# A stencil's border strips: added and subtracted on GpSimd, then one corner matrix instead of two on TensorE

## The diff under test

GpSimd makes, for each sequence, one strip of p_b0 + X1 and one of p_b0 - X1, each 32 partitions by 256 columns, in the room of p_a0, as soon as VectorE has finished X1 (l0_in). The second waits for the first. TensorE waits for both (halo_ok) and multiplies each by the corner of lapT: two border products for a sequence instead of four. The new step has slots of its own in GpSimd's order: 4 and 19 (0.75 and 13.75 in the first pair).

```diff
+      "halo": (4, 19)                       # AT
+      "halo": (0.75, 13.75)                 # AT_FIRST
...
+        halo = [t[:, 0, :] for t in p_a0]
...
+                for b in seqs("halo", j, n):
+                    pool.wait_ge(l0_in, 2 * j + b + 1)
+                    for m, op in ((1, ALU.add), (0, ALU.subtract)):
+                        far = slice(0, HALO) if m else slice(P - HALO, P)
+                        nc.gpsimd.tensor_tensor(halo[b][far, :], p_b0[b][far, m, :], X1[b][far, m, :], op).then_inc(halo_ok, 1)
+                        pool.wait_ge(halo_ok, 2 * (2 * j + b) + 2 - m)
                 for b in seqs("res1", j, n):
...
                     for m, mat, x in ((0, gradT, X1), (0, lapT, p_b0), (1, gradT, X1)):
                         pe.matmul(GF[b][:, m, :], mat[:, m, m * P:(m + 1) * P], x[b][:, m, :],
                                   start=(m == 0 and mat is gradT), stop=False)
-                    for mat, x in ((gradT, X1), (lapT, p_b0)):
-                        for m in range(2):
-                            near, far = (slice(P - HALO, P), slice(0, HALO))[::1 - 2 * m]
-                            pe.matmul(GF[b][near, m, :], mat[far, 1 - m, m * P + near.start:m * P + near.stop],
-                                      x[b][far, 1 - m, :], start=False, stop=False)
+                    pe.wait_ge(halo_ok, 2 * (2 * j + b) + 2)
+                    for m in range(2):
+                        near, far = (slice(P - HALO, P), slice(0, HALO))[::1 - 2 * m]
+                        pe.matmul(GF[b][near, m, :], lapT[far, 1 - m, m * P + near.start:m * P + near.stop],
+                                  halo[b][far, :], start=False, stop=False)
                     pe.matmul(GF[b][:, 1, :], lapT[:, 1, P:2 * P], p_b0[b][:, 1, :],
                               start=False, stop=True).then_inc(l0_mm, 1)
```

More of the change, by code:

```diff
@@ L78 @@
       "out": (35, 51.25), "store": (36.75, 57.5), "prods_p": (0.5, 18.75), "prods": (0.75, 14), "diffs": (2, 16.5),
[1 row of a table removed]
+      "edges": (2.75, 16.75), "halo": (4, 19), "l0": (4.75, 18.75), "x1": (4.75, 18.25), "relu": (5.25, 18.75),
       "x1_turn": (6.25, 21.5), "x1T": (6.75, 20), "res1": (13, 20.75), "down": (8.5, 21.75), "hid": (8.25, 20.75),
@@ L92 @@
             "x4": (28, 46.75), "s_fill": (4.25, 4.25), "s_bq": (7.75, 7.75), "s_w2": (34.25, 34.25),
-            "prods_p": (0.25, 7), "prods": (5.5, 6), "diffs": (5.5, 13), "edges": (5.5, 13.25), "l0": (3.25, 19.5),
+            "prods_p": (0.25, 7), "prods": (5.5, 6), "diffs": (5.5, 13), "edges": (5.5, 13.25), "halo": (0.75, 13.75), "l0": (3.25, 19.5),
             "x1": (5.75, 18.25), "relu": (3, 11.5), "x1_turn": (3.75, 21), "x1T": (3.75, 13), "res1": (5.75, 21.75),
@@ L294, in adapter_to_attention_kernel @@
         bias_loaded = [sem(f"bias_loaded{n}") for n in range(RING)]
-        prods = sem("prods")
+        prods, halo_ok = sem("prods"), sem("halo_ok")
         l0_in, l0_mm, x1_pre, x1_ok, x1_tr, x1T_ok = (
```

## The computation

```python
def _L0_cond_ref(f, A_grid, B_grid, dt):
    Af = A_grid[None] * f[:, None]
    Bf = B_grid[None] * f[:, None]
    gradv_Af = _grad(Af[:, 0], 1) + _grad(Af[:, 1], 2)
    gradvv_Bf = _grad2(Bf[:, 0], 1) + _grad2(Bf[:, 1], 2) + _grad(_grad(Bf[:, 2], 2), 1) + _grad(_grad(Bf[:, 2], 1), 2)
    df = -gradv_Af + gradvv_Bf * 0.5
    return jnp.maximum(f + df * dt[:, None, None], 0.0)
```

## Baseline

| | before |
|---|---|
| median of 3 runs | 933.13 us |
| profiled execution, span | 929.6 us |
| TensorE (PE) busy | 856.0 us, 92% |
| VectorE (DVE) busy | 742.4 us, 80% |
| ScalarE (ACT) busy | 727.5 us, 78% |
| GpSimd (POOL) busy | 237.6 us, 26% |
| chain of work that ended last | PE 58%, ACT 19%, DVE 7%, issue 3% |
| 388 to 492 us, one pair in the middle (104.0 us) | PE 100.4 us busy, DVE 90.4, ACT 90.2, POOL 29.6 |

### Its profile

One profiled execution on the slowest core, in us unless ns is written; L12 is line 12 of the kernel. 1 busy time (PEld: TensorE's weight loads), 2 busy tenths in 40 slices (PEclk: granted clock), 3 DMA queues, 4 the chain that ended last, 5 costly groups with the idle time before them and its releaser, 6 DMA issues.

```text
span 929.6 us, 18071 instructions
## 1 busy us (share of the span) xinstructions
PE 856.0 (92%) x5630; PEld 659.5 (71%) x5715; DVE 742.4 (80%) x2377; ACT 727.5 (78%) x1897; POOL 237.6 (26%) x236
## 2 busy tenths in 40 slices
PE   7775878999999999999999999999999999999987
PEld 6454656777777777777777777777777777777766
DVE  8556888898898898898898898898897898866542
ACT  1122978979898888979898888979898888988763
POOL 2232123224123323223123323223123323120000
PEclk9777899999999999999999999999999999999999
DMA  9813644554447363654447363554447363555400
GB/s 258 250 50 101 188 136 138 154 162 138 132 131 187 98 168 105 168 160 136 133 131 188 98 170 104 169 161 132 136 131 188 98 170 102 158 161 167 140 12 23
DMA packets 133081, 130.88 MB, mean 141 GB/s; under 512 B 18265, under 2 KB 123481, under 8 KB 132969
## 3 DMA queue, kind: packets, MB, share of 16 engines
q1 hardware_dynamic: 101616, 112.02, 42.9%
q10 hardware_dynamic: 31370, 17.71, 6.9%
HBM read 112.61 MB, written 17.07 MB: 140 GB/s over the span
## 4 chain that ended last, share of the span: by engine, by line
PE 58%; ACT 19%; DVE 7%; issue 3%; POOL 0%; ACTq 0%; DVEq 0%
PE ff_ps L1340 11%; PE ff_ps L1321 8%; PE PT_ps L1376 8%; ACT Pr L1073 5%; PE G L1144 5%; PE G L1136 5%; PE scores_ps L1361 4%; PE ctx_ps L1398 3%; ACT L1073 3%; DVE bias L931 2%; PE scores_ps L1358 2%; PE ff_ps L1307 2%; ACT tanh L1055 2%; ACT ffT L1059 2%; ACT PT L1086 2%
## 5 line engine op out<-in xcount | busy, mean ns | idle before, releaser
L1073 ACT ACTIVATE Pr<-bias,nmax 128x256 f32<-128x256 f32 x512 | 255.7, 506 | 35.0 <-DVE nmax L931 34.5
L931 DVE CUSTOM_DVE_ANT_0 bias<-scores_ps,bias 128x256 f32<-128x256 f32 x512 | 194.0, 420 | 48.1 <-PE scores_ps L1361 27.9
L1086 ACT ACTIVATE PT<-PT_ps 128x512 f32<-128x512 f32 x256 | 152.2, 595 | 51.8 <-PE PT_ps L1376 47.1
L1376 PE MATMUL PT_ps<-ident,Pr 128*128 128x128 f32 x1024 | 155.6, 274 | 8.0 <-ACT Pr L1073 8.0
L560 POOL TENSOR_TENSOR rstd<-var,half_neg 128x2 f32<-128x2 f32 (+1 forms) x64 | 43.2, 674 | 387.6 <-DVE var L684 252.4
L1376 PEld LDWEIGHTS PT_ps<-ident,Pr 128*128 128x128 f32 x1024 | 119.6, 140 | 16.8 <-ACT Pr L1073 13.2
L1321 PE MATMUL ff_ps<-ctxT,w 128*128 128x256 f32 x480 | 117.2, 387 | 12.8 <-ACT ffT L1059 10.7
L1340 PE MATMUL ff_ps<-w,ffT 128*128 128x256 f32 x480 | 113.1, 381 | 0.2 <-DVE ffT L908 0.2
L1321 PEld LDWEIGHTS ff_ps<-ctxT,w 128*128 128x128 f32 x480 | 86.3, 190 | 32.5 <-ACT ffT L1059 16.2
L1361 PE MATMUL scores_ps<-k_stack,q_stack 96*128 96x256 bf16 x512 | 98.7, 273 | 7.3 <-issue 2.1
L1073 ACT ACTIVATION_READ_ACCUMULATOR Pr<-bias,nmax 128x1 f32 x512 | 100.5, 196 | 0.0
(11 more groups left out here) (216 smaller groups left out, 1637.2 us busy)
## 6 DMA issues: line engine op xcount, KB each, us to landing
bias<-in_fside_Bx16xSxS_dram SPq DMA_DIRECT2D x256, 256.0 KB, 3.2
part_dram<-front ACTq DMA_DIRECT2D x32, 384.0 KB, 2.8
q_stack<-part_dram SPq DMA_DIRECT2D x32, 192.0 KB, 3.2
k_stack<-part_dram SPq DMA_DIRECT2D x32, 192.0 KB, 3.9
F<-in_x_dram SPq DMA_DIRECT2D x16, 256.0 KB, 3.7
ada<-rows_dram SPq DMA_DIRECT2D x16, 256.0 KB, 5.3
q_stack<-part_dram SPq DMA_DIRECT2D x32, 128.0 KB, 3.2
k_stack<-part_dram SPq DMA_DIRECT2D x32, 128.0 KB, 3.8
```

Source lines behind the costliest of these rows:

```text
L931: nc.vector.tensor_tensor_reduce(out=t, in0=SP_[:, n % 2, q * S:(q + 1) * S], in1=t, scale=-1.0, scalar=BIG, op0=ALU.add, op1=ALU.min, acc ...
L1073: ins = nc.scalar.activation(Pr[:, n % PR, q, :], bias[:, n // CH % RING, 2 * (n % CH) + q, :], ACT.Exp, bias=nmax[:, n, q:q + 1], scale=-1.0,
L1086: nc.scalar.activation(PT[:, m % BATCH, :, :].rearrange("p c q -> p (c q)"), TP[:, m % 2, :], ACT.Identity).then_inc(pt_ok, 1)
L1376: ins = pe.transpose(TP[:, m % 2, c * S + q * P:c * S + (q + 1) * P], Pr[:, m % PR, q, c * P:(c + 1) * P], ident[:, :])
```

## Timing with the edit

Change in run time: -0.45%.

The changed kernel took 930.31 us (median of 7 runs, 926.96 to 932.63), the kernel before 933.13 us in the same set. The ratio over all executions is 0.9955, 95% interval 0.9935 to 0.9974: faster, by 0.26 to 0.65%. It compares the means, which lie 4.1 us apart, where the medians lie 2.8 us apart. Single executions of one kernel lie up to 7.5 us apart, so a single profile says nothing on the total; it says a lot about each stage.

The account below looks back on a forecast made before the run. TensorE was taken to bound the kernel, busy 100.4 of 104.0 us of a middle pair. Savings of 8 x 0.49, 7 x 0.2 and 0.85 make 6.2 us; two thirds, 4 us, gave 929.2 us, range 926.2 to 932.8.

Parts of the forecast that it names:

- its sum: Whole kernel: 8 x 0.49, 7 x 0.2 and 0.85 make 6.2 us that TensorE gives back.
- discount of a third: Whole kernel: two thirds of 6.2 us counted, 4 us, since a faster TensorE only waits where ScalarE and VectorE hold the chain.
- Four of eight border instructions go, 0.49 us a sequence: Each sequence's border products on TensorE: eight hold it 0.98 us, and removing four saves 0.49 us.
- In the first sequence, at the lower clock, 0.85 us: Very first sequence, at a lower granted clock: removing the second four border instructions saves TensorE nearer 0.85 us.
- The second sequence of a pair keeps its 0.49 us: Second sequence of each pair: GpSimd is idle 15.41 us, the strips fit in, and the 0.49 us is kept.
- The first sequence of a pair keeps 0.2 us: First sequence of a pair: strips delay GpSimd's copy, TensorE's transposes are held 0.2 to 0.3 us, about 0.2 us kept.

## Review

### Why the prediction was right, and where its steps were not

The forecast was 929.2 us and faster by about 0.4%; 930.31 us and 0.45% (0.26 to 0.65%) came. The number held, but its sum put the gain in the wrong place, and that it held was partly luck.

**Main cause.** The gain comes from the first of eight pairs, where the pipeline fills and TensorE runs in part at the lower granted clock. With the change in the first pair alone the kernel took 930.48 us, a ratio of 0.9958 (0.9941 to 0.9974), as much as the whole change (0.9955); with the change in the seven later pairs alone it took 933.83 us, 1.000 (0.9986 to 1.0014). So some 4 us (2.4 to 5.5) go in the first pair and at most 1.3 us in the others. The sum had 1.3 us for the first pair and 4.8 us for the others before its discount of a third; one was too small and the other too large, and the errors nearly cancelled.

**"Four of eight border instructions go, 0.49 us a sequence."** Nearly right: at full clock the border products hold TensorE 0.98 us a sequence before and 0.55 us after, 0.43 us less.

**"In the first sequence, at the lower clock, 0.85 us."** Right where the clock stays low: of two kernels that differ there, VectorE waits 6.15 us for the sum with four products and 5.30 us with two, both at half the full clock (1.2 of 2.4 GHz). In the profile of the kernel before, full clock came back during these products, and the wait was 5.43 us, only 0.13 us longer than after the change.

**"The second sequence of a pair keeps its 0.49 us."** Nearly right. In a middle pair GpSimd is idle 14 us ahead of those strips and nothing waits for them. With the change in the second sequences alone each middle pair was 0.39 us shorter.

**"The first sequence of a pair keeps 0.2 us."** Wrong; this is the term that failed. The strips took 0.72 us each, close to the 0.65 us forecast, and 1.53 us together against 1.4. But GpSimd's copy of 1/sum (the reciprocals of the attention's row sums), with the handing over between the instructions, came 1.17 us late and not 0.84 us; TensorE's transposes, which wait for it, came 0.65 us late and not 0.2 to 0.3. TensorE gets back 0.43 us at the products, so such a sequence loses 0.2 us. Together a middle pair won 0.12, 0.22 and 0.19 us in three profiles with all its strips, which is what 0.39 us less that loss leaves, where 0.69 us was in the sum before the discount for other engines; for seven pairs that is 0.8 to 1.5 us, not 4.8, or 3.2 with the discount. No kernel tested the discount by itself.

**Not in the sum: the start is worth more than one wait.** The strips stand in GpSimd's order ahead of its zeroing of V, and wait for VectorE. So the zeroing moved from 9.7 us to 24.8 us, away from a row of small VectorE operations that lead to the first stencil. In the kernel before, one of these took 1.41 us beside the zeroing; with the zeroing alone put late it took 0.16 us, the first stencil's input was ready 1.27 us earlier, and the ratio was 0.9991 (0.9979 to 1.0003). With the change whole but the zeroing early, the ratio was 0.9966 (0.995 to 0.9982). The Trainium skill, "GPSIMD Engine Reference", section "Key points", says that GpSimd shares its SBUF interfaces with VectorE, in contention with VectorE instructions in a 2-port performance mode or with two SBUF inputs. The traces agree that GpSimd holds VectorE up: 1.41 us against 0.16 us for the same 128x16 operation. It has one input, and the traces don't show whether it ran in such a mode.

**Open.** 1.27 and 0.85 us make 2.1 us, and less where the clock rises early; the first pair's gain is 3.9 us (2.4 to 5.5) by the ratio and 2.7 us by the medians (933.20 to 930.48). The rest isn't traced to an instruction. All kernels need the same time, within 0.4 us, from the thirteenth copy of 1/sum (near 775 us) to the end, so it arises earlier. The stretch from the first stencil's sum (near 29 us) to the first copy of 1/sum (near 148 us) took 119.0 us in the profile before, 116.0 and 122.2 us in two profiles of the same changed kernel, and in all of them the granted clock moves between its two levels there. So single profiles can't place 2 us in it. The clock itself is a rival for part of the gain: of one kernel's executions the faster ones had more of it (924.37 us at a mean of 0.980, 931.88 us at 0.968, both with the change). Straight lines through each kernel's executions, read at a mean clock of 0.970, put the kernel with the first pair alone 2.8 us ahead of the kernel before (931.1 to 933.9 us); this is an estimate, and whether the change gives the start more full clock or happened to meet it is not shown. Also open is why the kernel with the second sequences alone, 0.39 us a pair ahead, had only 0.9989 (0.9975 to 1.0003); 7 x 0.39 us would be 0.9971. Its executions had the lower clock, a median of 0.969 against 0.971 before.

### What to carry to other kernels

Work moved to an idle engine is free only if nothing stands behind it in that engine's order: look for the next instruction, who waits for it, and how much slack that wait has. Here the copy behind came 1.2 us late, its reader had 0.5 us of slack, and the remaining 0.65 us was more than the 0.43 us saved. A new wait early in an engine's order also moves everything behind it, for better or worse, so test the order and the work apart. And a term at the start of a pipeline, where engines wait for one another in turn, can weigh more than the same term repeated in every steady step.

### What the hardware showed that was not expected

- VectorE operations on 16 columns, 0.16 to 0.23 us alone, can take 0.9 to 2.5 us beside GpSimd instructions and then end with one of them: 11.08 us against 11.04 us beside a zeroing, 9.74 us against 9.71 us beside an elementwise product.
- A 32x256 f32 addition on GpSimd takes 0.72 us, where 128x512 takes 1.28 us: half the columns (on a quarter of the partitions) cost 0.56 of the time. From one instruction to the next that waits for it went 0.08 us (strip to strip) and 0.16 us (strip to copy).
- Two profiles of the same changed kernel stood 5.7 us apart at the first copy of 1/sum (144.50 and 150.16 us) and had 0.978 and 0.968 as mean granted clock. The steady part repeated within 0.5 us in five pairs.
